# Layer 2 of a four-layer routed network: gathers and bias sums in order of need, its first products inside the end of layer 1

## The edit

Order on the sync queue: the table of the batch order is written first, and the gathers of cond rows start on it. Each unit's w1 load follows its cond gather. The last sorted group's x rows and coefficients are gathered in the iteration of unit 7, not of unit 9. The eight coefficient gathers of a group are gone: the coefficients travel with the mixes in the same DRAM row, and four transfers (`load_coef`) fetch them after the sorted rows have landed. In the layer 3 loop the prefetch runs one group ahead of the stores.

VectorE: the biases of unit 0 and of the sorted groups are spread over the expert sums by a quota (`add_biases`), each after the sum of that tile; the last group's first bias comes in pass 15 (before: in pass 13).

TensorE: the layer 1 loop ends before the turn and the adapters of its last tile, and `route` interleaves these, the last gates and cond products with the w1 products of passes 0 and 1 (before: turn, adapters and gates came first). The gate's broadcast product stands between the two tiles of pass 0's output. ScalarE and GpSimd follow that order.

The diff, cut to its core:

```diff
-    mixed3_d = nc.dram_tensor("mixed3_scratch", [B, AGG], F32, kind="Internal").ap()
-    sorted3_d = nc.dram_tensor("sorted3_scratch", [B, AGG], F32, kind="Internal").ap()
+    mixed3_d = nc.dram_tensor("mixed3_scratch", [B, AGG + S * E2], F32, kind="Internal").ap()
+    sorted3_d = nc.dram_tensor("sorted3_scratch", [B, AGG + S * E2], F32, kind="Internal").ap()
...
+                if p == 0 and k == 0:
+                    pe.wait_ge(x_new, 4 * GROUPS - 1 + FIRST)
+                    order_of = products(0, (0,)) + products(0, (1,)) + products(1, (0, 1))
+                else:
+                    order_of = [n for f in fs for n in products(f, (0, 1))]
+                for i, (f, c, a, w) in enumerate(order_of):
+                    if p == 0 and w and (i == 0 or order_of[i - 1][3] == 0):
+                        pe.wait_ge(c_lo, 4 * GROUPS + GT)
...
+        def expert_out(pe, p, e, tiles=range(GT)):
...
+        def write_order(dve):
+
+            dve.wait_ge(order_mm, 1)
+            dve.tensor_scalar(table[0:1, 0:TARGETS], ps[7][0:1, ORDER_AT:ORDER_AT + TARGETS], 0.0, float(B - 1),
+                              ALU.max, ALU.min).then_inc(order_new, 1)
...
-        def sort_mixed(sp, g, batches):
+        def sort_rows(sp, g, batches):
 
             for s in range(GT * TB):
                 sp.dma_start(sorted3_d[GT * TB * g + s:GT * TB * g + s + 1], mixed3_d[bass.ds(batches[s], 1)])\
-                  .then_inc(sorted3_out, 16)
+                  .then_inc(rows_in[g], 16)
+
+        def load_coef(sp, g):
+
+            sp.wait_ge(rows_in[g], 16 * GT * TB)
+            src = sorted3_d[GT * TB * g:GT * TB * (g + 1), AGG:].rearrange("(t b) (r e) -> b r t e", t=GT, e=E2)
+            for k in range(TB):
+                sp.dma_start(coef_sorted[k * S:(k + 1) * S, tile_of(g):tile_of(g) + GT, :], src[k])\
+                  .then_inc(coef_in[g], 16)
...
+            sp.wait_ge(order_new, 1)
             for q in range(1, UNITS + 1):
-                experts = [sp.value_load(table[0:1, expert_at(p):expert_at(p) + 1], min_val=0, max_val=E2 - 1)
-                           for p in range(first_pass(q), last_pass(q) + 1)]
-                if q > 1:
-                    load_w1(sp, first_pass(q), experts[0])
-                    batches = batch_values(slot_of(q, 0))
+                batches = batch_values(slot_of(q, 0))
                 gather_cond(sp, q, batches)
                 if q == 1:
-                    load_w1(sp, first_pass(q), experts[0])
-                if not SORTED <= q < UNITS:
-                    g = sorted_of(q)
+                    sp.wait_ge(table_done, 1)
+                    sp.wait_ge(w1_out, 16 * (GROUPS - 2))
+                    for p in (E2, E2 + 1):
+                        load_w1(sp, p)
+                    sp.wait_ge(x1_out, 16 * SORTED)
+                    sp.wait_ge(coef_out, 16 * TB)
+                elif q < UNITS:
+                    load_w1(sp, first_pass(q))
+                g = q - 1
+                if g == DENSE:
+                    batches = batch_values(GT * TB * g)
+                if g < SORTED:
                     gather_x(sp, g, batches)
-                    if q == 1:
-                        sp.wait_ge(coef_out, 16)
-                    gather_coef(sp, g, batches)
-                    load_w1(sp, last_pass(q), experts[1])
-                    sort_mixed(sp, g, batches)
-            sp.wait_ge(sorted3_out, 16 * (SLOTS + 1))
+                    if q > 1 and last_pass(q) > first_pass(q):
+                        load_w1(sp, last_pass(q))
+                    sort_rows(sp, g, batches)
+                    load_coef(sp, g)
+            load_w1(sp, PASSES - 2)
+            load_w1(sp, PASSES - 1)
...
-                    prefetch(sp, G)
+                    if G.later(1):
+                        prefetch(sp, G.later(1))
                     store_y(sp, G)
 
+                prefetch(sp, V0)
...
+                    n = GT * (G.g - 1)
+                    l1_main(pe, G, 1, EARLY)
+                    if not n1:
+                        cond2(pe, n)
+                    l1_turn(pe, G, 0)
+                    l1_main(pe, G, 1, MIDDLE)
+                    if n >= 0:
+                        cond2(pe, n if n1 else n + 1)
+                    l1_adapt(pe, G, 0)
+                    if n1 and n >= 1:
+                        gate(pe, n - 1)
+                    l1_main(pe, G, 1, LATE)
+                    if not n1:
+                        gate(pe, n - 1)
+                        return
+                    cond(pe, n1, 1)
...
-                    gate(pe, GT * SORTED - 1)
-                    expert_in(pe, 0, (0,))
+                    last = Group(1, PAIRS, 1)
+                    expert_in(pe, 0, (0, 1))
+                    l1_turn(pe, last, 1)
+                    expert_in(pe, 0, (2,))
+                    l1_adapt(pe, last, 1)
+                    cond2(pe, GT * SORTED)
                     for tt in range(GT):
-                        cond2(pe, GT * SORTED + tt)
-                    expert_in(pe, 0, (1,))
-                    expert_in(pe, 1, (0,))
+                        gate(pe, GT * DENSE + tt)
+                    expert_in(pe, 0, (3,))
+                    cond2(pe, GT * SORTED + 1)
+                    expert_in(pe, 1, (0, 1))
                     for tt in range(GT):
                         gate(pe, GT * SORTED + tt)
-                    expert_in(pe, 1, (1,))
-                    expert_out(pe, 0, None)
+                    expert_in(pe, 1, (2, 3))
+                    expert_out(pe, 0, None, (0,))
                     gate_top(pe)
+                    expert_out(pe, 0, None, (1,))
...
+                    write_order(dve)
                     write_table(dve, link)
-                    dve.wait_ge(bias_in, 16 * 3)
-                    dve.wait_ge(x_new, 4 * GROUPS + GT + FIRST)
-                    for k in range(E2 * GT):
-                        add_expert_bias(dve, 0, at, coef, k)
-                    dve.wait_ge(bias_new, E2 * GT)
                     for p in (1, 2):
                         for tt in range(GT):
                             add_expert(dve, p, tt, at + tt, coef[:, at + tt, p:p + 1])
                             if p == 1:
                                 k, par, _, piece = fixed_piece(4 + tt)
                                 split_lo(dve, k, par, piece)
-                    dve.wait_ge(table_done, 1)
-
-                    def bias_sorted(g, ks):
-
-                        if 0 in ks:
-                            dve.wait_ge(xs_in[g], 16 * 2 * GT * TB)
-                        for k in ks:
-                            add_expert_bias(dve, 1 + g, tile_of(g), coef_sorted, k)
-
-                    bias_sorted(0, range(E2 * GT))
-                    turns = {0: range(0, 1), 1: range(1, 3), 2: range(3, 4), 3: range(4, 6)}
+
+                    def add_biases(begin, end):
+
+                        if begin == 0:
+                            dve.wait_ge(bias_in, 16 * 3)
+                        for n in range(begin, end):
+                            u, k = n // (E2 * GT), n % (E2 * GT)
+                            if u and k == 0:
+                                dve.wait_ge(xs_in[u - 1], 16 * GT * TB)
+                                dve.wait_ge(coef_in[u - 1], 16 * TB)
+                            if u:
+                                add_expert_bias(dve, u, tile_of(u - 1), coef_sorted, k)
+                            else:
+                                add_expert_bias(dve, 0, at, coef, k)
+
+                    quota = [1, 1, 1, 1, 1, 2, 1, 2] + [2] * 16 + [1, 2, 1, 2, 0, 0, 0, 0]
+                    assert sum(quota) == E2 * GT * GROUPS
+                    given = 0
                     for p in range(E2, PASSES):
                         q = unit_of(p)
-                        if p == EXTRA_AT:
-                            for g in range(SORTED):
-                                dve.wait_ge(xs_in[g], 16 * 2 * GT * TB)
+                        g = sorted_of(q)
+                        if p == first_pass(q):
+                            for other in ([g] if p < EXTRA_AT else range(SORTED)):
+                                dve.wait_ge(xs_in[other], 16 * GT * TB)
+                                dve.wait_ge(coef_in[other], 16 * TB)
...
+                            if given:
+                                dve.wait_ge(bias_new, given)
                             add_expert(dve, p, tt, x_at[tt], coef_pass[:, p, tt:tt + 1])
-                            if q < SORTED:
-                                bias_sorted(sorted_of(q) + 1, turns[2 * (p - first_pass(q)) + tt])
+                            n = quota[GT * (p - E2) + tt]
+                            if n:
+                                dve.wait_ge(x_new, 4 * GROUPS + GT * p + tt + 1 + FIRST)
+                                add_biases(given, given + n)
+                            given += n
```

(131 more changed lines are left out.)

4 lines of the change are left out of this document (2 added, 2 removed).

## The computation

```python
x = x + _L0_ffn_ref(_L0_cond_ref(x, ...), ...)
x = x + _L1_ffn_ref(_L1_cond_ref(x, ...), ...)   # base_out + adapters weighted by sparsemax(logits)
x = x + _L2_ffn_ref(_L2_cond_ref(x, ...), ...)
x = x + _L3_ffn_ref(_L3_cond_ref(x, ...), ...)

# cond of layers 1 to 3: one 32x32 mix and one row bias for each batch
out = jnp.einsum('boi,bih->boh', agg_w, x) + agg_b[:, :, None]

# ffn of layer 2: h is its cond
gate_scores = softmax(concat([h, modality_ratio], -1) @ gate_w + gate_b)
top_val, top_idx = jax.lax.top_k(gate_scores, 2)
pre = jnp.einsum('bsd,edf->ebsf', h, w1) + b1[:, None, None, :]
act = jnp.stack([tanh(pre[0]), gelu(pre[1]), silu(pre[2])])
expert_out = jnp.einsum('ebsf,efd->ebsd', act, w2) + b2[:, None, None, :]
for i in range(2):
    j = top_idx[:, 0, i]                          # one choice for a whole batch
    moe_out += top_val[..., i:i + 1] * expert_out[j, batch_idx]
```

## The kernel as it stood

| | before |
|---|---|
| time, median of 3 runs | 560.97 us (560.78 to 565.05) |
| profiled execution: its own time, span | 567.28 us, 565.4 us |
| PE (TensorE) busy | 504.8 us, 89% of the span |
| VectorE, ScalarE, GpSimd busy | 46%, 37%, 38% |
| mean granted clock of TensorE | 0.938 |
| load of one w1 (2 MB), issue to landing | 8.1 us median |
| copy of one batch's mixes, 4.1 KB, DRAM to DRAM, issue to landing | 5.0 us median |

### Its profile

The page is one execution under the profiler, slowest core; times in us unless marked ns, Lnnn a source line. Parts: engine busy times, 40 slices in busy tenths (PEclk is TensorE's granted clock), DMA queues, the critical chain, the costliest instruction groups (busy, mean ns, idle before and its releaser), DMA issues.

```text
span 565.4 us, 10057 instructions
## 1 busy us (share of the span) xinstructions
PE 504.8 (89%) x3122; PEld 452.2 (80%) x3122; DVE 258.6 (46%) x653; ACT 209.9 (37%) x380; POOL 214.2 (38%) x165
## 2 busy tenths in 40 slices
PE   8889999999999997996799998999980569999887
PEld 7578988999999997984688887888870559887676
DVE  3865565577776773486305334252200411533222
ACT  2532123232333320360444817447382065632210
POOL 3245566444334432122123424223332031555634
PEclk8879999999999996898999999999995699999989
DMA  7975853256576530503858575685972440012323
GB/s 295 261 251 145 243 201 90 60 159 197 200 210 193 188 115 37 170 5 115 279 205 320 166 252 186 205 296 160 319 275 72 154 116 2 13 39 65 83 64 108
DMA packets 58162, 92.06 MB, mean 163 GB/s; under 512 B 20120, under 2 KB 41240, under 8 KB 56040
## 3 DMA queue, kind: packets, MB, share of 16 engines
q1 hardware_dynamic: 56944, 88.02, 49.4%
q10 hardware_dynamic: 1168, 3.42, 1.8%
HBM read 72.74 MB, written 18.95 MB: 162 GB/s over the span
## 4 chain that ended last, share of the span: by engine, by line
PE 55%; SPq 22%; issue 10%; DVE 5%; ACT 3%; DMA 2%; ACTq 1%; POOL 0%; DVEq 0%
PE bank L407 15%; PE bank L419 10%; PE bank L511 5%; PE bank L376 5%; SPq L989 5%; SPq L969 5%; PE bank L369 5%; PE bank L528 5%; SPq L976 4%; SPq L983 4%; PE bank L473 3%; SPq L922 2%; PE bank L463 2%; PE bank L434 2%; ACT act_f L604 2%
## 5 line engine op out<-in xcount | busy, mean ns | idle before, releaser
L528 PE MATMUL bank<-w_rows,act_hi 128*128 (+1 forms) x304 | 98.5, 406 | 27.9 <-DVE x_rows L708 22.7
L511 PE MATMUL bank<-cond_hi,w_rows 128*128 128x256 f32 x608 | 113.9, 288 | 0.0
L1741 POOL TENSOR_TENSOR act_lo<-act_f,act_hi 128x512 fp32r<-128x512 f32 x38 | 50.5, 1328 | 137.3 <-ACT act_hi L614 137.3
L511 PE MATMUL bank<-cond_lo,w_rows 128*128 128x256 f32 x304 | 89.6, 295 | 13.7 <-issue 5.1
L859 POOL TENSOR_TENSOR cond_lo<-cond_f,cond_hi 128x512 fp32r<-128x512 f32 x48 | 72.5, 1510 | 77.0 <-ACT cond_hi L536 73.4
L511 PEld LDWEIGHTS bank<-cond_hi,w_rows 128*128 128x128 f32 x608 | 98.0, 198 | 0.4
L528 PEld LDWEIGHTS bank<-w_rows,act_hi 128*128 128x128 f32 x304 | 57.3, 193 | 41.5 <-DVE x_rows L708 23.1
L871 POOL TENSOR_TENSOR x_rows<-x_rows,ffn_bias 128x512 f32<-128x512 f32 (+1 forms) x48 | 63.8, 1329 | 62.9 <-DVE act_f L738 55.6
L604 ACT ACTIVATE act_f<-bank,small 128x256 f32 (+1 forms) x148 | 60.5, 470 | 62.7 <-PE bank L511 59.4
L511 PEld LDWEIGHTS bank<-cond_lo,w_rows 128*128 128x128 f32 x304 | 60.1, 198 | 17.8 <-issue 11.7
L536 ACT ACTIVATE cond_hi<-cond_f 128x512 fp32r<-128x512 f32 x48 | 30.1, 627 | 99.8 <-DVE cond_f L646 51.1
(11 more groups left out here) (188 smaller groups left out, 691.1 us busy)
## 6 DMA issues: line engine op xcount, KB each, us to landing
w_rows<-w_scratch SPq DMA_DIRECT2D x16, 2048.0 KB, 8.1
windows<-in_windows SPq DMA_DIRECT2D x12, 512.0 KB, 5.9
stage<-in_w SPq DMA_DIRECT2D x12, 512.0 KB, 4.8
w_scratch<-w_rows SPq DMA_DIRECT2D x6, 1024.0 KB, 5.5
cond_f<-c_scratch SPq DMA_DIRECT2D x72, 64.0 KB, 3.0
x_rows<-in_x SPq DMA_DIRECT2D x8, 512.0 KB, 7.0
x_scratch<-x_rows SPq DMA_DIRECT2D x7, 512.0 KB, 6.1
c_scratch<-cond_rows SPq DMA_DIRECT2D x14, 256.0 KB, 4.1
```

The costliest lines, as they stand in the source:

```text
L511: mm = pe.matmul(ps[SIDE[k]][:, (f % 2) * GR:(f % 2 + 1) * GR], (w1h, w1l)[a][:, p % E2, c, f * P:(f + 1) * P], (ch, cl)[w][q % 2][:, c, : ...
L528: mm = pe.matmul(ps[OUT[tt]][:, :], (ah, al)[a][p % 2][:, c, tt * P:(tt + 1) * P], rhs, start=(c == 0 and (a, w) == THREE[0]), stop=(c == ...
L1741: pool.tensor_tensor(al[p % 2][:, 2 * k:2 * k + 2, :], af[:, 2 * k:2 * k + 2, :], ah[p % 2][:, 2 * k:2 * k + 2, :].bitcast(F32), ALU.subtr ...
```

## A guess before measuring

TensorE was taken to bound the kernel, except in three places around layer 2 where something else does. Gains and charge, 11 + 5 + 3 + 1 - 3 = 17 us, took 561 to 544 us, range 533 to 554.

## Timing with the edit

Run time went up by 2.5%.

The changed kernel takes 576.3 us (median of 4, 574.3 to 580.2) against 562.65 us on the same chip: ratio 1.025, 95% interval 1.018 to 1.032. It is slower. An execution runs in a faster or a slower state; the medians are of all executions, the ratios of those in the faster one.

A forecast was written before the change was run, and what follows sets the result against it.

The forecast's parts named there:

- Pass 16 earlier: Layer 2, last sorted group: gathering its rows sooner and moving its first bias removes PE's 22.7 us wait; 11 us counted.
- Products between the turn, adapters and gates: End of layer 1: dense products put between these should fill 3.5 us and lift part of the clock; 5 us.
- an earlier order: The 5.3 us wait for the split of w2 behind six bias sums shrinks; 3 us, since w1 must still land.
- The sync queue: Layer 2: added transfers, the sorted rows' landing wait and later w1, less 3.8 us of dropped issues; 3 us loss in total.
- The wait's size: Sync queue: waiting for the sorted rows to land takes about 4 us, set beside a 5.0 us median landing.
- earlier prefetch: Layer 3: prefetching earlier gains 1 us.
- The way to the other side: Queue wait makes each period 3 us longer than PE's; six units lose 18 us, 567 us; chance 0.04 for slower.

The follow-up runs named there:

- both mends together: The changed kernel with the four coefficient transfers issued one iteration later and the last six bias sums given out in pass 15: 535.4 us, 0.949 of before.

## Afterwards

### Why the prediction was wrong

The forecast was 544 us, 17 us faster; the kernel became 14 us slower (576.3 against 562.65 us, ratio 1.025). The main cause of the slowdown is one wait in the program order of the sync queue: after each group's sorted rows are issued, `load_coef` holds the queue until they have landed, 39.2 us in seven waits, and all later gathers and w1 loads come late. With the four coefficient transfers issued one iteration later, and nothing else changed, the queue no longer waited and the kernel took 541.6 us, 0.962 of before (0.954 to 0.971): the wait cost about 35 us.

- **Pass 16 earlier, because the last group's rows are gathered sooner: forecast 11 us.** Right in mechanism. The 22.7 us wait of PE is gone, and from pass 15 to pass 16 it takes 23.7 us instead of 35.8, 12 us less. That the size fits is in part luck: PE now waits 10.7 us for w1 of pass 16 there, and with the queue's wait taken out the stretch takes 17.2 us, a gain of 18.6.
- **Products between the turn, adapters and gates, and an earlier order: forecast 5 + 3 us.** Right in sum. From the third-last turn of layer 1 to pass 3 it takes 63.3 us instead of 72.5, 9 us less; no run shows the two terms apart.
- **The sync queue: forecast a loss of 3 us in total. This is the step that failed.** The queue's period, from one unit to the next, had been given as 23.5 us, nearly PE's own; the change takes away 3.8 us of issues and adds 2 us of issues and a wait of some 4 us in every unit. That is over 2 us more for each period on the forecast's own figures, and so 13 us for six units, not 3 for all. It was larger still: the wait was about 6.5 us in the five units that have two w1 loads ahead of the row copies, and the period 27.4 us on average. PE then waited for w1 at the start of each of units 1 to 8, and passes 3 to 14 took 163.9 us instead of 140.3, 24 us more.
- **The wait's size was read from the wrong place.** The forecast took about 4 us from the 5.0 us median landing of a row copy in the kernel before. There one 2 MB load was issued just ahead of the copies; the other, in five of seven groups, had been issued 16 to 17 us ahead of them and had landed some 8 us or more before the first. The change issues both within 6 us ahead of the copies, and both are still on their way when these are issued. With the second load moved behind them, the median landing in this stretch fell from 7.8 to 3.3 us and the kernel took 558.6 us; with the first load put back ahead of the cond gather the waits fell from 39.2 to 24.7 us and it took 562.8 us. So two edits act together: the wait in the queue costs about 17 to 21 us even with one of the two loads moved away (562.8 and 558.6 us against 541.6), and the second load directly ahead of the copies adds the other 14 to 18.
- **The clock came on top, and the forecast had no term for that.** In passes 5 to 14 the granted clock was 1.00 (2.4 GHz) in the kernel before and 0.94 on average after. In the stretches around the waits of 6.0, 3.2 and 2.6 us for w1, with PE busy before and behind them, it was 0.80, 0.79 and 0.79: part of each was granted at 1.2 GHz. The same products kept PE busy for 120.1 us there, and for 112.0 us at a clock of 1.00 in the variant whose queue does not wait. So beside 16 us of idle time in this stretch the waits cost 8 us of slower products.
- **Layer 3: forecast a gain of 1 us for its earlier prefetch, and nothing for its start. A missed wait.** The last bias sum moved from ahead of pass 15 into pass 16. The loads of layer 3's bias and weights wait for it in the sync queue, ScalarE stands 11.8 us for these weights ahead of its copies of x, and PE waits 6.2 us for those. With the last six bias sums given out in pass 15 the kernel took 569.0 us against 576.3, and its trace shows 11 us less from pass 17 to the end. With both mends together it took 535.4 us. The earlier prefetch in layer 3 makes the products up to the last tile 7 us shorter and leaves 24 stores of one batch each to the end, whose issue outlasts the last sum by 8 us: nothing is left of it in the traces, though no clean timing of it alone was had.
- **The way to the other side was named and thought too unlikely:** a queue period 3 us longer than PE's over six units, w1 late at units 8 and 9, 567 us, with a chance of 0.04. That is what happened in kind: the period became 4 us longer, passes 3 to 14 lost 24 us and not 18, and w1 was late for unit 8 (10.7 us at pass 16), while for unit 9 no wait for w1 shows. The missed wait at layer 3, which this way did not have, brings the time beyond 567 us. To give it more weight it needed only the forecast's own per-unit figures to be multiplied by the number of units.

### What to carry to other kernels

Where one queue issues the transfers of a loop in program order, a wait for a landing inside it stops every later issue, even of transfers that depend on nothing; put the dependent transfer one iteration later, behind work that is independent of it, and the same bytes delay nothing else (541.6 us instead of 576.3). Charge a cost per iteration by the number of iterations before comparing it with one-time gains, and compare the queue's new period with that of the engine it feeds. When work is spread to later places, look up who waits for its last piece.

### What the runs showed of the hardware

A 4.5 KB copy from DRAM to DRAM took from 1.8 to 9.8 us from issue to landing in the changed kernel: 5.9 to 9.8 us where two 2 MB loads had been issued on the same queue within 6 us ahead, 1.8 to 2.9 us in the last group, where the nearest had been issued 7.6 us ahead of the first. A 2 MB load in the units with two of them landed in 8.4 to 9.2 us when it was the first of the pair and in 10.6 to 11.4 us when it was the second, issued about 5 us later; in the kernel before, with the loads further apart, the median was 8.1 us.

Layer 0, the same code in every kernel, ended up to 9 us apart between the profiled executions (layer 1 begins at 96.3 to 105.1 us). The granted clock of the first 48 us differed between them: 1.00 in the execution with 96.3 us, 0.82 in that of the kernel before (102.2 us) and 0.86 in the one with 105.1 us. A difference of a few us between two profiled spans says nothing before such a stretch is taken out.
